# First scores of the later query blocks as two 64-row products; scan and last stage in one program

### What does this kernel compute?

```python
q = apply_rope(h @ Wq); k = apply_rope(h @ Wk); v = h @ Wv
scores = einsum('bkgqd,bkpd->bkgqp', qg, k) * D ** -0.5
scores = where(causal, scores, -1e30)
out = einsum('bkgqp,bkpd->bkgqd', softmax(scores), v) @ Wo
...
# last stage: experts with a capacity of tokens / 8 rows, once per choice k of 2
pos = offsets[:, None] + arange(capacity)          # slots of each expert
xe = where(valid, xf[tok_idx], 0)
ye = gelu(xe @ w1[e]) @ w2[e]                      # w1: 8x128x512, w2: 8x512x128
out = out + scatter(ye) * expert_weights[:, k]
```

### What was edited?

For query blocks 4 to 7 the first scores (n = 640, 768, 896, 1,024 columns) are no longer cut at 512 columns with a contraction of 128 rows, but in two equal halves of the keys: one is the product of rows 0 to 63 (high queries in `x1`, high keys in `k1`), the other of rows 64 to 127 (high queries, which now lie in these rows of `x2`, and the second copy of the high keys). They go to two banks of PSUM, and the maximum reads them as one strided tile. The queries' remainder is left out of these maxima. So that `x2` has the high queries in rows 64 to 127, it changes halves with the row of maxima, and `k2` with it. At the end, scan and last stage become one program; five sends of batch 1 move into the scan; the order of the last routing steps changes; the weights of the last experts are laid out on the host as they are loaded, and `w2` is loaded after two fetches of the last stage rather than at the end of the scan.

```diff
+        def first_scores(step, n):
+
+            if n > BANK:
+                return banks(step, 2 * BANK).rearrange("p (s n) -> p s n", s=2)[:, :, 0:n // 2]
+            return banks(step, n)
...
-                    ps = banks(step, n)
+                    ps = first_scores(step, n)
...
-                    for c0 in range(0, n, BANK):
-                        c1 = min(c0 + BANK, n)
-                        mm = e.matmul(ps[:, c0:c1], x1[g % 2][:, h, qs], k1[g % 3][:, c0:c1], start=True, stop=True)
+                    if n > BANK:
+                        e.matmul(ps[:, 0, :], x1[g % 2][0:D, h, qs], k1[g % 3][0:D, 0:n // 2], start=True, stop=True)
+                        mm = e.matmul(ps[:, 1, :], x2[g % 2][D:P, h, qs], k1[g % 3][D:P, n // 2:n], start=True, stop=True)
+                    else:
+                        mm = e.matmul(ps, x1[g % 2][:, h, qs], k1[g % 3][:, 0:n], start=True, stop=True)
...
-                e.memset(k2[i][D:P, :].bitcast(F32), 1.0).then_inc(consts, 1)
+                e.memset(k2[i][0:D, :].bitcast(F32), 1.0).then_inc(consts, 1)
...
-                        e.scalar_tensor_tensor(k2[g % 3][0:D, cc], banks(("rot",) + key, BANK)[0:D, :], -float(D) ** -0.5, k1[g % 3][0:D, cc].bitcast(F32),
+                        e.scalar_tensor_tensor(k2[g % 3][D:P, cc], banks(("rot",) + key, BANK)[D:P, :], -float(D) ** -0.5, k1[g % 3][D:P, cc].bitcast(F32),
...
-                    ps = banks(step, n)
-                    e.tensor_tensor_reduce(ps, ps, mask_1[:, SEQ - n:SEQ], 1.0, -3.0 * NEG, ALU.add, ALU.min,
+                    ps, mask = first_scores(step, n), mask_1[:, SEQ - n:SEQ]
+                    if n > BANK:
+                        mask = mask.rearrange("p (s n) -> p s n", s=2)
+                    e.tensor_tensor_reduce(ps, ps, mask, 1.0, -3.0 * NEG, ALU.add, ALU.min,
...
-                        e.dma_start(x2[g % 2][0:D, h, cc].bitcast(F32), other[i][rows, :]).then_inc(q_in[g % 2][r].sem, 16)
+                        e.dma_start(x2[g % 2][D:P, h, cc].bitcast(F32), other[i][rows, :]).then_inc(q_in[g % 2][r].sem, 16)
...
+    plan.append(("prob", late))
     while pend:
         summed()
-    plan += [("send", late - 1, i) for i in range(TPB)]
-    plan += [("out", last, 0), ("out", last, 1), ("stats", last, 0), ("count", late), ("place", late), ("stats", last, 1), ("w_hi",), ("rstd3", last)]
-    plan += [("dev3", last), ("prob", late), ("weigh", late)]
+    plan += [("send", late - 1, i) for i in range(NG - 11, TPB)]
+    plan += [("out", last, 0), ("out", last, 1), ("stats", last, 0), ("count", late), ("place", late), ("weigh", late), ("stats", last, 1), ("w_hi",), ("rstd3", last)]
+    plan += [("dev3", last)]
...
+    elif b == BATCH - 3:
+        for i in range(NG - 11):
+            steps.setdefault(27 + i, []).append(("send", b, i))
...
-                e.dma_start(to, a["w1_1"][half * E1 // 2:(half + 1) * E1 // 2, :, :].rearrange("e h f -> h e f")).then_inc(taken, 16)
-            e.wait_ge(scan_dve.sem, scan_dve.at[last])
-            e.dma_start(w2[:, :, :, :], a["w2_1"].rearrange("e (c f) n -> f e c n", f=P)).then_inc(w2_in, 16)
-
-        with nc.Block() as block:
...
+                e.dma_start(to, a["w1_1"][:, half * E1 // 2:(half + 1) * E1 // 2, :]).then_inc(taken, 16)
+
+        return vector, tensor, scalar, gpsimd, sync
...
+            e.wait_ge(second.slotted, 1)
             for n in range(NBUF - 1):
                 fetch(n)
+                if n == 1:
+                    e.dma_start(w2[:, :, :, :], a["w2_1"]).then_inc(consts_in[0], 16)
...
+        def tensor(e):
+            scan[1](e)
+            last[1](e)
...
+        with nc.Block() as block:
+            block.vector(vector)
+            block.tensor(tensor)
```

More of the change, by code:

```diff
@@ L963, in gpsimd @@
                         for h in range(G):
-                            e.memset(x2[w][D:P, h, :].bitcast(F32), 0.0).then_inc(by_pool, 1)
+                            e.memset(x2[w][0:D, h, :].bitcast(F32), 0.0).then_inc(by_pool, 1)
                         e.wait_ge(by_pool, 1 + (w + 1) * G)
@@ L1033, in sync @@
                     for h in range(G):
-                        e.dma_start(x2[g % 2][D:D + 1, h, c * BANK:(c + 1) * BANK].bitcast(F32),
+                        e.dma_start(x2[g % 2][0:1, h, c * BANK:(c + 1) * BANK].bitcast(F32),
                                     shift[c][h * QPC:(h + 1) * QPC, :].bitcast(F32)).then_inc(rows_in[g % 2][c].sem, 16)
@@ L2437, in selective_scan @@
 def selective_scan(nc, sems, a, u_mem, w_tap, w_in, x, h_t, h, row, tokens, bias, spare, wo, marks, weights, loaded, mod_t, gate_bc, ident, eps,
-                   stats, mv, first, slots_in, sent, sorted_out, sorted_slot, back, begun_scan, rooms, second, w_split, w_from, w2, w2_in):
+                   stats, mv, first, slots_in, sent, sorted_out, sorted_slot, back, begun_scan, rooms, second, w_split, w_from):
     plan = scan_plan()
@@ L3082, in sync, with capacity_experts @@
             for half, (to, taken) in enumerate(w_from):
-                e.dma_start(to, a["w1_1"][half * E1 // 2:(half + 1) * E1 // 2, :, :].rearrange("e h f -> h e f")).then_inc(taken, 16)
-            e.wait_ge(scan_dve.sem, scan_dve.at[last])
-            e.dma_start(w2[:, :, :, :], a["w2_1"].rearrange("e (c f) n -> f e c n", f=P)).then_inc(w2_in, 16)
-        with nc.Block() as block:
[L3088 to L3098, removed]
+                e.dma_start(to, a["w1_1"][:, half * E1 // 2:(half + 1) * E1 // 2, :]).then_inc(taken, 16)
+        return vector, tensor, scalar, gpsimd, sync
+def capacity_experts(nc, sems, a, w_split, first, second, consts_in, past, x, row, room, old_gates, w2, back, bias, gate_bc, ident, sent,
                      slots_in, by_token, out):
@@ L3383, in program, with vector, scalar, gpsimd @@
         second = SecondChoice(nc, sems, first, second_room)
-        selective_scan(nc, sems, a, u_mem, w_tap, w_in, x, h_t, h, row, tokens, bias, spare, wo, marks, scan_tiles, scan_in, mod_t[1], gates[1][0], ident, eps,
-                       stats, mv, first, slots_in, sent, sorted_out, sorted_slot, back, begun_scan, rooms, second, w_split, w_from, w2, w2_in)
+        scan = selective_scan(nc, sems, a, u_mem, w_tap, w_in, x, h_t, h, row, tokens, bias, spare, wo, marks, scan_tiles, scan_in, mod_t[1], gates[1][0], ident, eps,
+                       stats, mv, first, slots_in, sent, sorted_out, sorted_slot, back, begun_scan, rooms, second, w_split, w_from)
         returned = [t[:, 0:table].rearrange("p (t n) -> p t n", n=HID) for t in (rooms[0], second_back)]
-        capacity_experts(nc, sems, w_split, first, second, (w2_in, 16), past, x, row, wo[:, :, :, :].rearrange("p k j n -> p (k j n)"),
+        last = capacity_experts(nc, sems, a, w_split, first, second, (w2_in, 16), past, x, row, wo[:, :, :, :].rearrange("p k j n -> p (k j n)"),
                          gates[0], w2, returned, bias, gates[1][1], ident, sent, slots_in, by_token, out)
+        def vector(e):
+            scan[0](e)
+            last[0](e)
+        def tensor(e):
+            scan[1](e)
+            last[1](e)
+        def scalar(e):
+            scan[2](e)
+            last[2](e)
+        def gpsimd(e):
+            scan[3](e)
+            last[3](e)
+        def sync(e):
+            scan[4](e)
+            last[4](e)
+        with nc.Block() as block:
+            block.vector(vector)
+            block.tensor(tensor)
+            block.scalar(scalar)
+            block.gpsimd(gpsimd)
+            block.sync(sync)
 def constants():
@@ L3436 @@
         "d_param": arr["L1_attn_D_param"].reshape(HID, 1), "w_out": arr["L1_attn_W_out"],
-        "router_w": arr["L1_ffn_router_w"], "w1_1": arr["L1_ffn_w1"], "w2_1": arr["L1_ffn_w2"],
+        "router_w": arr["L1_ffn_router_w"], "w1_1": arr["L1_ffn_w1"].transpose(1, 0, 2), "w2_1": arr["L1_ffn_w2"].reshape(E1, F1 // P, P, HID).transpose(2, 0, 1, 3),
         "bias": arr["L1_ffn_bias"].reshape(1, 1, HID),
```

### What does the profiler show before the change?

The page is one execution under the profiler, slowest core; times in us unless marked ns, Lnnn a source line. Parts: engine busy times, 40 slices in busy tenths (PEclk is TensorE's granted clock), DMA queues, the critical chain, the costliest instruction groups (busy, mean ns, idle before and its releaser), DMA issues. The chain is left out here.

```text
span 1749.2 us, 26907 instructions
## 1 busy us (share of the span) xinstructions
PE 1484.5 (85%) x8683; PEld 1027.8 (59%) x8683; DVE 1211.5 (69%) x2820; ACT 796.6 (46%) x1384; POOL 1176.0 (67%) x1037
## 2 busy tenths in 40 slices
PE   4799899999999999999999998999976646444993
PEld 3466566766666766666766657888853222223993
DVE  6976766666776576676576613666479998995774
ACT  2245445345544345444344543534466866532431
POOL 3377677577777577777577775465677675866774
PEclk7799999999999999999999999999988868675997
DMA  6253343333332212231222103024475544542335
GB/s 181 63 108 75 78 82 74 85 73 85 73 88 64 57 37 49 62 73 37 49 57 54 37 13 90 10 65 116 115 182 145 132 121 125 141 138 82 89 106 157
DMA packets 130897, 151.72 MB, mean 87 GB/s; under 512 B 15827, under 2 KB 88927, under 8 KB 130760
## 3 DMA queue, kind: packets, MB, share of 16 engines
q1 hardware_dynamic: 123592, 135.40, 32.8%
q0 software_dynamic: 7168, 14.62, 2.8%
HBM read 65.56 MB, written 34.21 MB: 57 GB/s over the span
## 5 line engine op out<-in xcount | busy, mean ns | idle before, releaser
L850 DVE CUSTOM_DVE_ANT_0 ring<-ring,mask 128x128 f32<-128x128 f32 (+7 forms) x512 | 384.1, 768 | 214.7 <-PE ring L708 213.7
L937 ACT ACTIVATE prob<-ring 128x512 f32<-128x512 f32 x576 | 317.3, 598 | 303.6 <-PE ring L723 300.2
L989 POOL TENSOR_TENSOR acc<-acc,prob 128x512 f32<-128x512 f32 x272 | 348.2, 1280 | 92.7 <-ACT prob L937 69.9
L708 PE MATMUL ring<-k,x 128*128 128x512 f32 (+3 forms) x768 | 246.9, 401 | 49.8 <-ACT prob L937 16.5
L739 PE MATMUL ps_o<-prob,v 128*64 128x256 f32 x2304 | 281.7, 386 | 1.1 <-issue 0.7
L722 PE MATMUL ring<-x,k 128*128 128x512 f32 x576 | 255.9, 444 | 5.9 <-ACT prob L937 5.2
L708 PEld LDWEIGHTS ring<-k,x 128*128 128x128 f32 x768 | 135.2, 195 | 157.4 <-issue 60.3
L723 PE MATMUL ring<-x,k 128*128 128x512 f32 x576 | 227.1, 394 | 0.0
L739 PEld LDWEIGHTS ps_o<-prob,v 128*64 128x64 f32 x2304 | 154.3, 137 | 102.7 <-issue 35.4
L986 POOL TENSOR_TENSOR acc<-prob 128x512 f32<-128x512 f32 x144 | 183.8, 1277 | 45.4 <-ACT prob L937 44.0
L3025 POOL TENSOR_TENSOR hc<-st,m_crep 128x1024 f32<-128x1024 f32 x64 | 149.6, 2340 | 81.0 <-DVE st L2711 70.9
(11 more groups left out here) (421 smaller groups left out, 2822.5 us busy)
## 6 DMA issues: line engine op xcount, KB each, us to landing
x<-other SPq DMA_DIRECT2D x256, 128.0 KB, 2.3
x_rep<-u_mem SPq DMA_DIRECT2D x64, 512.0 KB, 4.8
x<-rot SPq DMA_DIRECT2D x128, 128.0 KB, 2.4
sorted_in<-zeros SPq DMA_DIRECT2D x3, 1548.0 KB, 11.4
e_sorted<-sorted_in SPq DMA_DIRECT2D x18, 258.0 KB, 3.5
sorted_out<-e_hid SPq DMA_DIRECT2D x18, 256.0 KB, 2.4
slots_in<-zeros SPq DMA_DIRECT2D x2, 2192.0 KB, 15.2
c_rows<-slots_in SPq DMA_DIRECT2D x16, 274.0 KB, 3.1
```

The lines of the kernel that those rows point to most:

```text
L708: mm = e.matmul(ps[:, c0:c1], x1[g % 2][:, h, qs], k1[g % 3][:, c0:c1], start=True, stop=True)
L850: e.tensor_tensor_reduce(ps, ps, mask_1[:, SEQ - n:SEQ], 1.0, -3.0 * NEG, ALU.add, ALU.min, neg_m[g % 2][:, c, h, qb % QPC:qb % QPC + 1]). ...
L937: e.activation(prob[i % NPROB][:, :], banks(("s2",) + key, BANK), ACT.Exp, scale=-1.0).then_inc(s2_exp.sem, 1)
L989: e.tensor_tensor(total[:, :], total[:, :], tile[:, :], ALU.add).then_inc(summed.sem, 1)
```

### How fast was the old version?

| | |
|---|---|
| median of three runs | 1750.59 us |
| the profiled execution's own time | 1751.08 us |
| its span | 1749.2 us |
| TensorE busy | 1484.5 us (85%) |
| VectorE busy | 1211.5 us (69%) |
| GpSimd busy | 1176.0 us (67%) |
| ScalarE busy | 796.6 us (46%) |
| L708, first scores, TensorE, 768 matmuls | 246.9 us busy |
| L850, maximum of the first scores, VectorE, 512 | 384.1 us busy, 768 ns each |
| L722 and L723, second scores, 1,152 matmuls | 255.9 and 227.1 us busy |

### What happened to the run time?

The kernel now needs 0.58% less time.

The changed kernel took 1740.82 us (median of 5 runs, 1734.85 to 1741.59) against 1748.52 us before on the same chip: ratio 0.9942, 95% interval 0.9922 to 0.9962, some 8 to 10 us faster. The forecast was 1714 us, with a range of 1695 to 1744.

A forecast was written before the change was run, and what follows sets the result against it. The prediction took attention to be bound by TensorE's instruction stream. From 1750.6 us it took 29 us for attention and 7 us for the end, giving about 1714 us, range 1695 to 1744.

The forecast's parts named there:

- The kernel is bound by TensorE in attention, and time taken out of it comes back nearly whole: Attention, 100 to 950 us: TensorE busy 817.8 of 850 us; savings return nearly whole if other engines keep up.
- The halves overlap, as column halves do: First scores, blocks 4 to 7: row halves overlap, leaving 0.19 of 0.37 us; column halves took 0.11 us each.
- This is worth 46 us: First scores of query blocks 4 to 7 in attention: 256 products save 0.18 us each, 46 us.
- A third of it (17 of the 46 us, 37%) goes to weight loads, changes of mode and new waits: Attention: a third off the 46 us for unhidden weight loads, array changes and ScalarE and GpSimd waits, leaving about 29 us.
- strongest way to the other side: Attention: halves do not overlap, 256 products pay two 0.1 us mode changes, 51 us; about 1794 us; slower given 0.09.
- The last stage begins 8 us sooner and 7 us are gained at the end: Kernel's end: merged programs and five moved sends start the last stage some 8 us before 1604.85; 7 us gained.

### Why the gain was 8 us and not 36

**The main cause: the halves ran beside each other as hoped, and the changes between 128-row and 64-row products took the time back.** The same product of half the keys, once with 64 rows and once with all 128, made kernels of 1740.8 and 1714.1 us, 26.6 us apart, with nothing else different; attention's last sums started at 1063.2 and 1035.9 us. With one 64-row product or with two, the kernel took the same (1740.8 us). So the second half costs nothing and the 64 rows cost 26.6 us. Between two 64-row pairs in a row there is no such cost: the second starts 304 ns after the first, against 287 ns between the same products with full rows.

Where the first score of query block 4 (640 keys) stands between the products of the second pass, the second scores, the stretch took 812 ns before, 1012 ns with two 64-row products and 611 ns with one full-row product of half the keys: the changes cost 400 ns there, twice the 200 ns that the halving saves. The 400 ns are 327 ns in place of 231 from the product ahead to the 64-row pair, 343 in place of 147 from the pair to the product behind, and 337 in place of 233 from that one to the next (medians). The gaps go with late weight loads. Between two second scores, and from one of them to a full-row first score, a load starts some 3 ns after the start of the matmul ahead and is hidden behind it. At a change from 128 to 64 rows it starts 0.33 us after that start, and at the change back 0.34 to 0.37 us after (320 and 384 columns). No run tells whether the late load makes the gap or whether both come from one cause. The Trainium skill, TensorEngine Tiling (Array Packing), section Tiling Modes, says that changing the tiling mode drains TensorE. The trace agrees as far as starts can show it, by the three gaps above.

**"The kernel is bound by TensorE in attention, and time taken out of it comes back nearly whole": right for the most part.** When TensorE streamed half the columns in full rows, the kernel was 27.8 us faster than with the same end and the old attention (1714.1 against 1741.9 us). It was not the whole: 256 times 0.18 us would have been 46 us.

**"The halves overlap, as column halves do": right for the row halves, but the column halves were no evidence for time saved.** The row halves start 3 ns apart (median), and the kernel with one of them takes as long as the kernel with both. The Trainium skill, TensorE: Matmul & The Clock Gate, section Why this matters for your kernels, has row tiles starting within 4 ns of each other; the trace agrees. The column halves start beside each other too, 7 ns apart, but one pair of 256-column products comes every 216 ns, 108 ns for each, and a full-width first score of 256 columns is followed after 117 ns. So next to full-width products of the same length they saved almost nothing. The forecast compared them with products of half the columns, sixteen of 128 that came about every 110 ns, while a first score of 128 columns is followed after 58 ns. That the row halves did save their columns was partly luck, then. Why the column halves gain so little stays open.

**"This is worth 46 us": mis-sized.** It was 256 products times 0.18 us, columns alone. The full-row product of half the keys, which streams just these columns, gained 27.8 us. Nine microseconds of the rest are additional standstill of TensorE (it was busy for 808 of 850 us, where it had been busy for 817); I did not resolve the remaining nine.

**"A third of it (17 of the 46 us, 37%) goes to weight loads, changes of mode and new waits": this is the step that failed.** The changes alone cost 26.6 us. Of the 27.8 us to be had, 1.2 us are left, and the change of attention by itself measured 0.9991 of the time before (0.9980 to 1.0002). The trace of the kernel before shows such a price already, behind its products with 64 output columns (timeline of TensorE):

```profile
629.12 0.60 PE L751 MATMUL ps_l<-acc,v_one 128*64 128x256 f32 x4
629.65 0.50 PE L722 MATMUL ring<-x,k 128*128 128x512 f32 x1
629.99 0.39 PE L723 MATMUL ring<-x,k 128*128 128x512 f32 x1
630.22 0.40 PE L722 MATMUL ring<-x,k 128*128 128x512 f32 x1
```

The first full-width product, at 629.65, comes 0.31 us after the last column pair, the one behind it 0.34 us later, and only the next after the usual 0.23 us. I put one tenth of a microsecond on a change and did not add up what an entry, an exit and the product behind it cost together, over 200 groups of 64-row products. These groups pay 0.13 us each on average (26.6 us over 200) and not 0.4: the full price falls on the lone ones between second scores, others stand at a product that changes the shape in any case, and part of what full rows save is waited away. My "strongest way to the other side" had the right mechanism, with 0.2 us for each product, but only together with halves that do not overlap.

Whether a place won or lost depended on what stood next to it. A single pair between second scores lost 200 ns for block 4 and 128 ns for block 5 (75 places, 9.3 us in all). Two pairs in a row share one entry and one exit: behind the turning of the maxima, ahead of the value products with their 64 output columns, such a place fell from 1511 to 1115 ns, and behind a rotation, also ahead of value products, from 1444 to 1106 ns (29 places, 10 us in all). Summed over the 200 places in the two traces, the change of attention came out 5 us ahead on TensorE, and attention ended 3 us sooner. A kernel in which the first scores stood two by two, to halve the changes, took four of the six PSUM banks for them and was 47 us slower with either row count, so its time tells nothing of the changes; in its single places two pairs together between second scores came out even with full rows (1,419 against 1,425 ns for blocks 6 and 7).

**"The last stage begins 8 us sooner and 7 us are gained at the end": right.** With the end alone changed the kernel took 1741.91 against 1748.18 us, ratio 0.9957 (0.9941 to 0.9972), 6 to 8 us. The wait of GpSimd between the programs is gone, and its last send of the first choice (of the two experts that each token has) starts at 1595.6 instead of 1599.7 us since five sends moved into the scan. What I had not seen is why this goes through to the end undiminished. TensorE's first transposes of the last stage came only 6.1 us sooner (1607.86 to 1601.74). But the end is set by GpSimd: the 32 sends of the second choice and the 64 scatters of the results, 96 indirect DMAs, one every 1.28 us in the median (a dozen of them take up to 1.8 us), with no wait in between. In the kernel before they run from 1605.66 to 1732.2 us, in the changed one from 1596.90 to 1722.8 us, 126 us in both. The chain of work that ended last in the kernel before shows this after TensorE's last matmuls:

```profile
1727.07 0.30 issue
1727.38 0.97 POOL by_token L3275
1728.35 0.30 issue
1728.65 0.97 POOL by_token L3275
1729.62 0.30 issue
1729.93 0.97 POOL by_token L3275
1730.90 0.30 issue
1731.20 2.19 DMA by_token<-c_res,c_goal
```

The start of that queue moved by 8.8 us, and the end of the profiled execution by 9.3 us; with the end alone changed it was 8.3 us for either. The room for more of this is small: VectorE has the last results at 1722.0 us in the kernel before and at 1716.4 us in the changed one, so GpSimd's last scatter ended 10.2 us behind them and now ends 6.3 us behind them.

### What carries over to other kernels?

Count the changes between product shapes on TensorE, not only the columns: a 64-row pair between full-row products had to save more than 400 ns here, which is some 880 columns at the 0.455 ns measured for each, before it gained anything, and it saved 200 ns or less. Two pairs together came out even between full-row products, and gained where the products behind them change the shape of the array anyway. And an engine that issues indirect DMAs back to back over a whole stage sets the end of it, so what counts is when its first one starts, as long as the results that it carries are ready.

### What did the runs show of the hardware that I had not expected?

- A change between 128-row and 64-row products stops the early weight load: 0.33 us from matmul start to next load on the way in and 0.34 to 0.37 us on the way out, against some 3 ns between two second scores; some 400 ns in all around one pair.
- The second matmul after the change back is late as well, 0.34 us behind the first where 0.23 us is usual.
- A product cut into 512 and 128 columns is dear by itself: 812 ns for 640 keys in a stretch where 697 ns are taken for 512 keys, though a product of 128 columns is otherwise followed after 58 ns.
- Two 128x64 column halves of 256 columns each start 7 ns apart, but the next pair comes only after 216 ns, so that they take about as long as full-width products one after the other (117 ns each).
